# B rows spread by a float32 column, one copy for the low, B and C rows, and a new order of the front's lists

**Profile.** One profiled execution on the slowest core, in us unless ns is written; L12 is line 12 of the kernel. 1 busy time (PEld: TensorE's weight loads), 2 busy tenths in 40 slices (PEclk: granted clock), 3 DMA queues, 4 the chain that ended last, 5 costly groups with the idle time before them and its releaser, 6 DMA issues.

```text
span 404.3 us, 3888 instructions
## 1 busy us (share of the span) xinstructions
PE 333.3 (82%) x1156; PEld 170.9 (42%) x1156; DVE 339.5 (84%) x514; ACT 229.5 (57%) x353; POOL 253.3 (63%) x185
## 2 busy tenths in 40 slices
PE   0799699999999888668657786678878888699987
PEld 0345457867647532123222342233424434335366
DVE  6699976585674686399999999989999999999673
ACT  2799559755762398845353453558535476445521
POOL 4553751632012300269999997999989999899610
PEclk9999899999999999559999998999999999999999
DMA  8200000000000000413333332233333153323001
GB/s 261 100 1 0 0 2 1 2 1 2 0 8 1 0 0 14 163 61 103 96 104 105 116 116 81 78 101 99 114 104 92 69 152 106 116 54 113 1 2 53
DMA packets 17575, 26.18 MB, mean 65 GB/s; under 512 B 1801, under 2 KB 6418, under 8 KB 17554
## 3 DMA queue, kind: packets, MB, share of 16 engines
q1 hardware_dynamic: 16210, 24.79, 20.0%
q10 hardware_dynamic: 1344, 1.14, 0.9%
HBM read 24.61 MB, written 1.31 MB: 64 GB/s over the span
## 4 chain that ended last, share of the span: by engine, by line
PE 35%; DVE 27%; issue 13%; ACT 11%; POOL 10%; DMA 2%; ACTq 0%; POOLq 0%; DVEq 0%
DVE SCR L1154 14%; DVE SCR L1142 7%; PE PS L309 7%; PE PS L316 7%; ACT PS L854 4%; POOL SCR L1350 4%; POOL XI L1350 2%; DMA ffn_int<-in_ffn_dram 2%; PE PS L405 2%; PE PS L530 2%; POOL SCR L1365 2%; PE PS L400 2%; PE PS L363 1%; PE PS L364 1%; PE PS L436 1%
## 5 line engine op out<-in xcount | busy, mean ns | idle before, releaser
L1154 DVE TENSOR_TENSOR_SCAN SCR<-PS,SCR 128x1024 f32<-128x1024 f32 x64 | 144.9, 2280 | 1.2 <-POOL SCR L1365 1.2
L854 ACT ACTIVATE PS<-DT,nega 128x511 f32<-128x511 f32 x128 | 83.1, 681 | 92.7 <-DVE SCR L1154 92.4
L1350 POOL TENSOR_TENSOR SCR<-SCR,PP 128x1024 f32<-128x1024 f32 x43 | 101.4, 2368 | 11.1 <-DVE SCR L1154 11.1
L530 PE MATMUL PS<-SCR,eye 128*128 128x512 f32 x176 | 85.1, 608 | 7.9 <-POOL SCR L1350 7.8
L1142 DVE TENSOR_TENSOR SCR<-DU,PS 128x1024 f32<-128x1024 f32 x48 | 57.5, 1199 | 1.3 <-PE PS L517 1.3
L1365 POOL TENSOR_TENSOR SCR<-DU,XI 128x512 f32<-128x512 f32 x32 | 41.0, 1281 | 25.6 <-DMA XI<-bc_rows 25.6
L530 PEld LDWEIGHTS PS<-SCR,eye 128*128 128x128 f32 x176 | 33.2, 194 | 41.3 <-issue 26.2
L1350 POOL TENSOR_TENSOR XI<-SCR,PP 128x1024 f32<-128x1024 f32 x20 | 47.5, 2383 | 2.5 <-DVE SCR L1154 2.5
L517 PE MATMUL PS<-H,sel 128*128 128x512 bf16 x48 | 19.8, 413 | 32.0 <-DVE SCR L1142 30.5
L1269 POOL TENSOR_SCALAR rstd<-moments 128x4 f32<-128x4 f32 x19 | 4.3, 224 | 58.4 <-DVE moments L930 57.5
L530 PE MATMUL PS<-XI,eye 128*128 128x512 f32 x80 | 39.6, 619 | 1.2 <-POOL XI L1350 1.2
(11 more groups left out here) (169 smaller groups left out, 585.0 us busy)
## 6 DMA issues: line engine op xcount, KB each, us to landing
PP<-bc_rows SPq DMA_DIRECT2D x64, 256.0 KB, 3.2
XI<-bc_rows SPq DMA_DIRECT2D x16, 256.0 KB, 3.3
out_dram<-X SPq DMA_DIRECT2D x3, 256.0 KB, 3.7
ffn_int<-in_ffn_dram ACTq DMA_DIRECT2D x1, 576.0 KB, 8.5
X<-in_x_dram SPq DMA_DIRECT2D x2, 256.0 KB, 3.7
X<-in_x_dram ACTq DMA_DIRECT2D x2, 256.0 KB, 6.0
sel<-in_sel_dram SPq DMA_DIRECT2D x1, 512.0 KB
att<-in_att_dram SPq DMA_DIRECT2D x1, 256.0 KB, 6.6
```

The source lines that it names most:

```text
L530: last = mm(bank_y[:, h, :], ident, term_ring[n % TERMS][:, h, :], start=False, stop=(n % NS == NS - 1), skip_group_check=True)
L854: last = activation(decay_ring[n % 2][:, h, 1:T], DT[g][:, h, 1:T], ACT.Exp, scale=nega[:, NS * h + s:NS * h + s + 1])
L1154: ve.tensor_tensor_scan(flat(state_ring[r]), flat(decay_ring[r % 2]), flat(drive_ring[r]), 0.0, ALU.mult, ALU.add).then_inc(scanned, 1)
L1350: gp.tensor_tensor(term_ring[n % TERMS], state_ring[r], c_ring[r].unsqueeze(1).to_broadcast([P, DH, T]), ALU.mult).then_inc(weighed, 1)
```

**Starting point.**

| what | value |
|---|---|
| median of the runs | 405.44 us |
| time of the profiled execution, and its span | 406.12 us, 404.3 us |
| busy over the span: PE, DVE, ACT, POOL | 333.3, 339.5, 229.5, 253.3 us |
| PE busy from 60 to 90 us, from 90 to 120 us | 29.90 of 30, 30.00 of 30 us |
| granted PE clock from 150 to 160, 160 to 170, 170 to 200 us | 1.00, 0.53, 0.81 |
| DVE and POOL busy from 300 to 350 us (loop) | 49.96 and 49.10 of 50 us |
| PE busy from 300 to 350 us (loop) | 42.62 of 50 us |

**Reference program.**

```python
x = x + rwkv_block(layernorm(x))      # time mix with a running max, channel mix with squared relu
x = x + ffn(layernorm(x))             # down(silu(gate) * up), 384 hidden
x = x + mamba_block(layernorm(x))
x = x + ffn(layernorm(x))

def mamba(xn):                        # 256 inner channels, 16 states
    xi, z = split(xn @ in_proj)
    xc = silu(causal_conv(xi, 4 taps) + conv_b)
    dbc = xc @ x_proj                 # 8 low rows, 16 rows of B, 16 rows of C
    dt = softplus(dbc[:8] @ dt_proj + dt_proj_b)
    for t: h = exp(dt_t * A) * h + (dt_t * xc_t) * B_t ;  y_t = sum_s h * C_t
    return ((y + xc * D_skip) * silu(z)) @ out_proj
```

**Patch.** B is spread by one float32 product: the moving rows are the 16 rows of B in `U`, and the weights are a column of the identity, repeated 128 times. With that the bf16 stack, its two subtractions on VectorE, its two copies on ScalarE, and the load of `sel` are gone. The low rows, B and C are taken from PSUM by one activation over 64 partitions; its bias, column 8 of the identity, gives the row of ones, so GpSimd's memset is gone. Eight semaphores of VectorE become one with a count. The lists of PE, ACT, DVE and POOL for the front have a new order.

```diff
-            sp.dma_start(sel[:], sel_in[:, 0:NS, :]).then_inc(loaded_s, 16)
...
             def dt_first_half(q):
-                pe.wait_ge(rest1, q + 1)
-                pe.wait_ge(bc_taken, q + 1)
+                pe.wait_ge(rows_taken, q + 1)
                 mm(PA[q], dtw[:, 0:P], LOW[q], start=True, stop=True).then_inc(dt_out, 1)
...
-                mm(bank_b, sel[:, s, :], ST[g], start=True, stop=True).then_inc(b_spread, 1)
+                mm(bank_b, eye[32:32 + NS, 32 + s:33 + s].to_broadcast([NS, P]), B_ROWS[g], start=True, stop=True).then_inc(b_spread, 1)
...
-            pe.wait_ge(stack3, B)
+            pe.wait_ge(rows_taken, B)
             pe.wait_ge(dt_made, B)
...
-                activation(LOW[q][0:RANK], PA[q][0:RANK], ACT.Copy).then_inc(low_made, 1)
...
-                activation(U[q][32:32 + 2 * NS], PA[q][32:32 + 2 * NS], ACT.Copy).then_inc(bc_taken, 1)
...
-                activation(ST[q], PA[q], ACT.Copy).then_inc(stack1, 1)
...
-                activation(ST[q][64:P], tile(q, 6)[64:P], ACT.Copy).then_inc(stack2, 1)
+            def take_rows(q):
+                act.wait_ge(xp_out, q + 1)
+                act.wait_ge(x_plus, q + 1)
+                act.wait_ge(normed[2], q + 1)
+                activation(U[q][0:32 + 2 * NS], PA[q][0:32 + 2 * NS], ACT.Identity,
+                           bias=eye[0:32 + 2 * NS, RANK:RANK + 1]).then_inc(rows_taken, 1)
...
-                ve.tensor_tensor(tile(q, 6)[64:P], PA[q][64:P], ST[q][64:P], ALU.subtract).then_inc(rest1, 1)
...
-                ve.tensor_tensor(ST[q][96:P], tile(q, 6)[96:P], ST[q][96:P], ALU.subtract).then_inc(stack3, 1)
...
-                gp.memset(LOW[q], 1.0).then_inc(ones_set, 1)
```

The end of the PE list, before and after (the first lists take sequence 0 through its mamba projections in the midst of the FFN of the others):

```diff
-                    (gate2, 3), (up1, 3), (up2, 3), (turn4, 1), (first_down, 3), (turn4, 2), (inputs, 1), (inputs, 2),
-                    (gates, 1), (turn4, 3), (gates, 2), (inputs, 3), (x_projection, 1), (gates, 3), (dt_late_half, 1),
-                    (x_projection, 2), (dt_late_half, 2), (dt_first_half, 1), (x_projection, 3), (dt_first_half, 2),
-                    (dt_late_half, 3), (dt_first_half, 3)):
+                    (up2, 2), (turn4, 0), (up2, 3), (first_down, 2), (first_down, 3), (turn4, 1), (inputs, 0),
+                    (inputs, 1), (turn4, 2), (gates, 0), (turn4, 3), (inputs, 2), (gates, 1), (inputs, 3), (gates, 2),
+                    (x_projection, 0), (gates, 3), (dt_late_half, 0), (dt_first_half, 0), (x_projection, 1),
+                    (x_projection, 2), (dt_late_half, 1), (dt_first_half, 1), (x_projection, 3), (dt_late_half, 2),
+                    (dt_first_half, 2), (dt_late_half, 3), (dt_first_half, 3)):
```

More of the change, by code:

```diff
@@ L42 @@
 TERMS = 6
+SMALL = 4
 EPS = 1e-5
@@ L148, in build @@
         BB = [XI[q][:, 1, :] for q in QS]
-        ST = [H[q][:, 0:T // 2].bitcast(BF16) for q in QS]
         LOW = [U[q][0:RANK + 1, :] for q in QS]
+        B_ROWS = [U[q][32:32 + NS, :] for q in QS]
         PS = [ctx.enter_context(nc.psum_tensor(f"PS{q}", [P, 2, T], F32)) for q in QS]
@@ L186, in build @@
         stats_made, var_eps = sem("stats_made"), sem("var_eps")
-        stats_turn, var_turn = itertools.count(1), itertools.count(1)
+        vector_part = sem("vector_part")
+        stats_turn, var_turn, part_turn = itertools.count(1), itertools.count(1), itertools.count(1)
         x_chan, x_ffn, x_mamba, x_last = (sem(n) for n in ("x_chan", "x_ffn", "x_mamba", "x_last"))
-        shift_set, shift_set4, plain_made, x_plain, ones_set = (
-            sem(n) for n in ("shift_set", "shift_set4", "plain_made", "x_plain", "ones_set"))
+        shift_set, shift_set4, plain_made, x_plain = (
+            sem(n) for n in ("shift_set", "shift_set4", "plain_made", "x_plain"))
         h_made, h2_made, h2_diff, key_mixed, rec_mixed = (
@@ L197, in build @@
             sem(n) for n in ("kept_exp", "added_exp", "under_exp", "over_exp"))
-        v_weighed, b_summed, a_summed, num_own, num_kept, den_kept, den_made, den_ln, den_inv, num_made, num_scaled = (
-            sem(n) for n in ("v_weighed", "b_summed", "a_summed", "num_own", "num_kept", "den_kept", "den_made",
-                             "den_ln", "den_inv", "num_made", "num_scaled"))
+        v_weighed, b_summed, a_summed, num_own, num_kept, den_made, den_ln, den_inv, num_made = (
+            sem(n) for n in ("v_weighed", "b_summed", "a_summed", "num_own", "num_kept", "den_made",
+                             "den_ln", "den_inv", "num_made"))
         wkv_made, att_out = sem("wkv_made"), sem("att_out")
-        x_att, x_plus, rec_out, rec_tanh, val_out, chan = (
-            sem(n) for n in ("x_att", "x_plus", "rec_out", "rec_tanh", "val_out", "chan"))
+        x_att, x_plus, rec_out, rec_tanh, val_out = (
+            sem(n) for n in ("x_att", "x_plus", "rec_out", "rec_tanh", "val_out"))
         keys_out, relu, key_sq = ([sem(f"{n}{m}") for m in range(RJ // 2)] for n in ("keys_out", "relu", "key_sq"))
@@ L209, in build @@
             sem(n) for n in ("hn_made", "gate_out", "gate_kept", "gate_silu", "up_out", "hidden", "down_out"))
[L210 to L213, removed]
+        xn_made, xi_out, conv_begun, z_out, z_silu, conv_done, xc_made = (
+            sem(n) for n in ("xn_made", "xi_out", "conv_begun", "z_out", "z_silu", "conv_done", "xc_made"))
+        xp_out, rows_taken, dt_out = (
+            sem(n) for n in ("xp_out", "rows_taken", "dt_out"))
         dt_made, du_first, du_made = (sem(n) for n in ("dt_made", "du_first", "du_made"))
@@ L217, in build @@
                              "y_summed"))
-        bc_taken, bc_stored = sem("bc_taken"), [sem(f"bc_stored{q}") for q in QS]
+        bc_stored = [sem(f"bc_stored{q}") for q in QS]
         c_loaded, b_loaded = [sem(f"c_loaded{r}") for r in range(RING)], [sem(f"b_loaded{r}") for r in range(2)]
@@ L256, in _ @@
             sp.dma_start(outp[:], outp_in).then_inc(loaded_s, 16)
-            sp.dma_start(sel[:], sel_in[:, 0:NS, :]).then_inc(loaded_s, 16)
             for q in QS:
-                sp.wait_ge(bc_taken, q + 1)
+                sp.wait_ge(rows_taken, q + 1)
                 sp.dma_start(bc_rows[q], U[q][32:32 + 2 * NS, :]).then_inc(bc_stored[q], 16)
@@ L412, in inputs @@
             def inputs(q):
-                pe.wait_ge(loaded_s, 80)
+                pe.wait_ge(loaded_s, 16 * SMALL)
                 pe.wait_ge(xn_made, q + 1)
@@ L429, in dt_late_half @@
             def dt_late_half(q):
-                pe.wait_ge(low_made, q + 1)
+                pe.wait_ge(rows_taken, q + 1)
                 mm(PB[q], dtw[:, P:DI], LOW[q], start=True, stop=True)
             def dt_first_half(q):
-                pe.wait_ge(rest1, q + 1)
-                pe.wait_ge(bc_taken, q + 1)
+                pe.wait_ge(rows_taken, q + 1)
                 mm(PA[q], dtw[:, 0:P], LOW[q], start=True, stop=True).then_inc(dt_out, 1)
@@ L486, in _ @@
-                    (gates, 1), (turn4, 3), (gates, 2), (inputs, 3), (x_projection, 1), (gates, 3), (dt_late_half, 1),
-                    (x_projection, 2), (dt_late_half, 2), (dt_first_half, 1), (x_projection, 3), (dt_first_half, 2),
-                    (dt_late_half, 3), (dt_first_half, 3)):
+                    (turn1, 0), (key_product, 0), (turn1, 1), (turn1, 2), (key_product, 1), (added, 0), (turn1, 3),
+                    (value_product, 0), (key_product, 2), (added, 1), (value_product, 1), (receptance_product, 0),
@@ new lines, in _ @@
+                    (value_product, 2), (value_product, 3), (added, 2), (key_product, 3), (numerator, 0),
+                    (receptance_product, 1), (added, 3), (att_output, 0), (numerator, 1), (receptance_product, 2),
+                    (att_output, 1), (turn2, 0), (numerator, 2), (receptance_product, 3), (first_keys, 0),
+                    (att_output, 2), (more_keys, 0), (numerator, 3), (channel_receptance, 0), (turn2, 1),
+                    (channel_values, 0), (turn2, 2), (first_keys, 1), (att_output, 3), (more_keys, 1),
@@ new lines, in _ @@
+                    (first_keys, 2), (channel_receptance, 1), (turn3, 0), (more_keys, 2), (turn2, 3), (gate0, 0),
+                    (channel_values, 1), (gate1, 0), (channel_receptance, 2), (first_keys, 3), (up0, 0),
+                    (channel_values, 2), (turn3, 1), (more_keys, 3), (up1, 0), (gate2, 0), (gate0, 1),
+                    (channel_receptance, 3), (turn3, 2), (channel_values, 3), (gate0, 2), (up2, 0), (gate1, 1),
+                    (up0, 1), (gate2, 1), (first_down, 0), (turn3, 3), (up0, 2), (up1, 1), (gate1, 2), (gate0, 3),
@@ new lines, in _ @@
+                    (gate2, 2), (up2, 1), (up1, 2), (gate1, 3), (up0, 3), (first_down, 1), (gate2, 3), (up1, 3),
+                    (up2, 2), (turn4, 0), (up2, 3), (first_down, 2), (first_down, 3), (turn4, 1), (inputs, 0),
+                    (inputs, 1), (turn4, 2), (gates, 0), (turn4, 3), (inputs, 2), (gates, 1), (inputs, 3), (gates, 2),
```

(122 more changed lines are left out.)

15 lines of the change are left out of this document (removed).

**Predicted.** The front was taken as bound by TensorE, then a tail of dependent steps, the loop by VectorE and GpSimd together. 405.4 - 6.5 + 2.5 gave about 401 us; predicted 401.0 us, range 395 to 405.5.

**After the run.** Change in run time: +0.52%.

With the change the kernel takes 408.18 us, the median of 20 runs (404.75 to 410.16), against 405.65 us before (20 runs, 404.47 to 407.69). The ratio is 1.0052 with a 95% interval of 1.003 to 1.0074: slower by half a per cent. The 20 runs lie in three groups: eight from 404.75 to 406.27 us, four from 407.97 to 408.33, eight from 409.24 to 410.16. The profiled execution of after is the slowest of them, 410.16 us; its span of 408.4 us is about 2 us longer than those of the runs near the median (406.2 to 406.5 us).

What follows compares the result with a forecast made beforehand.

Steps and rivals of the forecast that it cites:

- The front starts the loop earlier by 6 to 7 us: Front, ahead of the loop: the loop was to start near 162 to 163 us instead of 169.2.
- Four convolutions in about 17 us, then 8 to 10 us of dependent steps to the loop: Front's tail: 24 convolution steps ending near 153 us, then silu, projection, one copy, two products and a softplus.
- A float32 spread takes about 1 us, and 2 us at the low clock: Loop, TensorE: a pair of products replaces one bf16 product of 413 ns, mostly hidden behind a scan of some 2.2 us.
- The first two spreads are exposed for about 1.5 us: Loop's start: the first two float32 spreads are not hidden, costing about 1.5 us.
- TensorE filled from 85% to 95% in the later loop costs 1 to 2 us: Later loop: 48 times 0.5 us more on TensorE, beside outputs, gates and downs, costs another 1 to 2 us.
- The strongest way to a slower time: Loop: spread late behind other products by 0.2 us and more in 48 units, 10 us, giving 409 us; slower 0.12.

**Why the prediction was wrong.**

The main cause of the measured outcome: in the loop of 64 units the float32 spread (the product on TensorE that puts a row of B on all partitions) costs 14.5 to 15.3 us, a little more than the 12.4 us that the rest of the change saves. The kernel before with the float32 spread alone put in took 419.83 us against 405.35; the changed kernel with the spread cut to one pass, and nothing else altered, took 392.91 us against 408.18.

The prediction was 401.0 us (range 395 to 405.5): the front, which is all that runs ahead of the loop, gains 6.5 us, and the loop pays back 2.5. Both terms had the right sign and both were too small: the profiled executions show 13.6 and 17.6 us. The two errors partly cancel, so the time is only 7 us off where the loop's term is 15 us off.

- **The front starts the loop earlier by 6 to 7 us.** Right in kind, too small: the loop's start moved from 168.59 to 155.04 us. The last FFN product of the front was forecast to end at about 130 us instead of 138.1, because the projections of sequence 0, 7 to 8 us, leave the stretch before it. It ended at 123.6 us (118.23 + 5.36). The new order also cut TensorE's idle time up to that product from 16.6 to 12.1 us, which the forecast left out; the last 2 to 3 us were not traced. With the old lists put back (one run) the loop began at 166.46 us, so the order is worth 11.4 us and the removed stack and copies 2.1.
- **Four convolutions in about 17 us, then 8 to 10 us of dependent steps to the loop.** The durations were near, the path was another. The convolutions took 16.98 us and ended at 146.2 us; the first multiply came 10.9 us later, against 12.9 us before. But from 128.2 to 153.9 us the chain that ended last (the work followed back from the last instruction) holds only TensorE's products, the projections of all four sequences, end to end, so the convolutions were no longer on the path. The gain forecast from the removed stack, 3 to 5 us, was 2.
- **A float32 spread takes about 1 us, and 2 us at the low clock.** Right: 1.05 us from its start to the next product in the chain, and 2.07 us where the granted clock was 0.50. The Trainium skill ("FP8 and Floating Point Precision", TensorE Precision Notes) says that true FP32 is "4 passes through PE array". The traces agree: one bf16 product of 512 columns takes 0.23 us (three products with zeros, added in one run, took 0.69 us), and a float32 pair 0.86 us from start to start in a row of such products, 3.7 times as long.
- **The first two spreads are exposed for about 1.5 us.** Too small: VectorE waits 2.03 and 2.16 us before its first two multiplies, where it waits 0.57 and 0.70 us with the one-pass spread. That is 2.9 us more. The granted clock is low there (0.71 from 150 to 160 us, 0.50 from 160 to 170), as it was at the loop's start before (0.53); no scan lies ahead of these multiplies, and all spreads go into a single PSUM bank, so multiply and spread of 2 us alternate. A third spread, at 174 us, comes 1.2 us late behind the first sequence's skip products (those with D_skip) and a total (the sum of a unit's weighed terms).
- **TensorE filled from 85% to 95% in the later loop costs 1 to 2 us.** This is the step that failed. Apart from those before the first two multiplies, VectorE's waits for TensorE in the loop are 15.5 us, against 3.8 us with the one-pass spread: 11.7 us more. The forecast took an average of 95% as room to spare. TensorE was busy 48.68 of 50 us from 300 to 350 us, and its work is not even: where an FFN product stands in the same queue as a spread and a total, the unit takes TensorE 3.82 us (1.05 + 1.91 + 0.86, from 322.99 to 326.81 us), while VectorE needs 3.31 us for a multiply and a scan (336.12 to 339.43 us). VectorE's multiplies are then 3.82 us apart too (324.08 and 327.90 us), and it waits 0.54 and 0.40 us for their spreads. From 292.6 to 332.8 us the chain is TensorE end to end, and VectorE waits 4.1 us in that stretch. Over the loop behind the first two multiplies it waits 4.5 us for spreads, 7.1 us for the sums of finished sequences, 2.8 us for FFN products and 1.1 us for other results. With one-pass spreads and only products with zeros added to TensorE's queue, 0.69 us in each of 48 units, the kernel went from 392.91 to 400.82 us: so added work on TensorE costs 7.9 us even where the spread stays short.
- **The strongest way to a slower time** was named as 0.2 us and more lost in each of 48 units, 10 us in all, 409 us. That 408.18 us is near is luck: the front's gain and the loop's loss were both some 7 us larger than in that sum. The place was another, too: 37 of the 48 multiplies do not wait for their spread, and the time goes at the loop's start, at the gates (VectorE's multiplies of a finished sequence's sum), and where an FFN shares TensorE's queue.

What stays open: in the profiled executions the loop is 16.6 us longer than with the one-pass spread (233.4 against 216.8 us). VectorE's waits for TensorE make up 14.6 us of that (19.7 against 5.1); the other 2 us stand in no wait that the trace lists. How the waits divide between TensorE's lack of time and the spread's own length is not settled. The products with zeros lengthen the loop by 7.1 us, but 5.0 of the 6.3 us that VectorE waits more for TensorE lie at the gates, ahead of which these products stand, and none before an FFN product. The opposite case, the totals as one-pass bf16 products with the float32 spread kept, took 403.02 us, with 7.6 us of waits for spreads, but its granted clock fell as well (mean 0.817).

**What to carry to other kernels.**

A product made wider on an engine that is mostly busy is priced by the busiest stretch of its queue, not by its average load: list what else that engine must do in the units where other work shares the queue, and compare the sum with the unit time of the engine that sets the pace. A gain in one stage and a loss in another should be measured apart, by undoing one part of the change; here the lists were worth 11.4 us and were hidden behind a spread that cost 14.5. A dependent step that hides behind a long instruction in the steady loop is bare in the first units, where that instruction isn't there yet.

**What the runs showed of the hardware.**

A low granted clock of TensorE did not by itself cost time here: where TensorE still brought its results early enough, VectorE kept busy. With the totals in one pass and the float32 spread kept the clock was 0.50 from 180 to 210 us and VectorE busy 10.00 of 10 us in each window of 10 us.
```profile
350.00:360.00 10.00, 8.51 (x12) 2.81 (x12) 7.83 (x11) 2.60 (x4) 7.27 (x8) 0.66 0.26 79
```

```profile
230.00:240.00 10.00, 8.77 (x13) 2.77 (x14) 10.00 (x8) 2.62 (x5) 7.52 (x8) 0.66 0.27 77
```

In the first, VectorE waits 1.58 us for an FFN product and 0.55 us for a spread; at the same step one sequence earlier, with a mean clock of 0.83 from 290 to 300 us, it waited 0.24 and 0.29 us. The low clock is not needed for a loss: from 330 to 340 us, at 1.00, VectorE waits 1.46 us for a finished sequence's sum and is busy 8.54 of 10 us.

The 20 runs of the changed kernel scatter over 5.4 us, the four of the one-pass spread over 0.4 us. The cause is open. The mean clock does not sort the runs: 0.966 stands beside 405.92 and 406.14 us and beside 409.24 us.

Less work on TensorE did not give the expected time back: with the totals in one pass the kernel took 403.02 us where 391 to 395 us was expected. The clock fell as well. With the totals in one pass the mean granted clock of the span was 0.817, against 0.967 in the changed kernel, and it was 0.50 (1.2 GHz) from 180 to 220 us, where the changed kernel had 1.00; TensorE was busy 31.62 us there at the low clock, and 35.17 us at the full clock in the changed kernel. What differs in what TensorE did is the totals of one pass in the place of float32 ones. The Trainium skill ("TensorE: Matmul & The Clock Gate", What's actually happening) says of this clock that "the default state is throttled, and activity releases the throttle"; these rows agree with it in direction. How much of the missing time the clock took is not shown.
